# A DLRM tower on one core: one-hots of a table partly by tensor_tensor, layer one and the fourth feature group in another order, the split of W1 ahead of the last take

## The diff under test

Three things change. In tables 1 to 8, VectorE's one-hots 2, 5 and 8 of a table (18 in all) are built by a `tensor_tensor` whose second input is the row number broadcast over 512 columns. For batches 1 and 2 the last group of features (group 4) is turned inside layer one of the batch before, between the passes with `z_hi` and `z_lo`; for batch 3 group 3 is turned after layer one and the hidden layer of batch 2 is turned ahead of groups 4 and 5, with two dummy matmuls in place of one. Of the split of W1, the first half moves ahead of ScalarE's last take and both halves ahead of the copies of the first products, on both engines.

```diff
-                if t > 0:
+                if 0 < t and more:
                     turn_h1(t - 1)
...
                 turn_z(t)
-                if more:
+                if t < T - 2:
                     turn(t + 1, 3)
+                    turn_within(t + 1, 4)
                 l1(t)
-                if more:
+                if t == T - 2:
+                    turn(t + 1, 3)
+                    turn_h1(t)
                     for g in range(4, len(slots_of(t + 1))):
                         turn(t + 1, g)
...
# TensorE, l1
                         if t == T - 1 and n == 0 and z is z_hi:
                             turn_pairs(t, 1)
+                        if t < T - 2 and z is z_hi:
+                            turn(t + 1, 4)
...
# TensorE, turn_features
-                    dummies(1)
+                    dummies(2)
...
# VectorE, pick
-                    dve.tensor_scalar(onehot[0:n, chunk(k, i) % RING, :], ids_bc[0:n, k % RAW, :],
-                                      row_ids[c][0:n, i:i + 1], None, ALU.is_equal).then_inc(onehot_ready[0], 1)
+                    if k > 0 and i % 3 == 2:
+                        dve.tensor_tensor(onehot[0:n, chunk(k, i) % RING, :], ids_bc[0:n, k % RAW, :],
+                                          row_ids[c][0:n, i:i + 1].to_broadcast([n, B]), ALU.is_equal).then_inc(onehot_ready[0], 1)
+                    else:
+                        dve.tensor_scalar(onehot[0:n, chunk(k, i) % RING, :], ids_bc[0:n, k % RAW, :],
+                                          row_ids[c][0:n, i:i + 1], None, ALU.is_equal).then_inc(onehot_ready[0], 1)
...
# VectorE, product
-                products_out(dve, dve.tensor_copy, t, n, 0)
                 if t == 0 and n == 0:
...
                     split_w1(0)
+                products_out(dve, dve.tensor_copy, t, n, 0)
+                if t == 0 and n == 0:
                     wait_picked(dve, NK - 1)
                     split_w1(1)
...
# ScalarE, product
                 if t == 0 and n == 0:
+                    split_w1(0)
                     take_pick(NK - 1)
+                    split_w1(1)
                 products_out(act, act.copy, t, n, 1)
-                if t == 0 and n == 0:
-                    for half in range(2):
-                        split_w1(half)
```

More of the change, by code:

```diff
@@ L249, in dlrm_tower, with steps @@
         block = ctx.enter_context(nc.Block())
-        def steps(pick, turn, product, blocks, turn_z, l1, turn_h1, l2):
+        def steps(pick, turn, turn_within, product, blocks, turn_z, l1, turn_h1, l2):
             for k in range(NK):
@@ L289, in dlrm_tower @@
         ring_uses = []
-        steps(lambda k: None, lambda t, g: ring_uses.append(("features", t, g)), lambda t, n: None, lambda t: None,
+        steps(lambda k: None, lambda t, g: ring_uses.append(("features", t, g)),
+              lambda t, g: ring_uses.append(("features", t, g)), lambda t, n: None, lambda t: None,
               lambda t: ring_uses.extend(("z", t, n) for n in range(len(z_parts(t)))), lambda t: None,
@@ L584, in turn_features @@
                         pe.wait_ge(products_taken[who], t * JOBS)
-                    dummies(1)
+                    dummies(2)
                 turn(t, g)
-            steps(pick, turn_features, product, blocks, turn_z, l1, turn_h1, l2)
+            steps(pick, turn_features, nothing, product, blocks, turn_z, l1, turn_h1, l2)
             pe.wait_ge(y_ready, T)
@@ L720, in column @@
                                          accum_out=y[:, t:t + 1]).then_inc(y_ready, 1)
-            steps(pick, turn, product, blocks, turn_z, l1, turn_h1, l2)
+            steps(pick, turn, turn, product, blocks, turn_z, l1, turn_h1, l2)
         @block.scalar
@@ L822, in turn_h1 @@
                     act.copy(h1t_hi[:, part, :], ring_h1(t, n)).then_inc(h1t_hi_ready, 1)
-            steps(pick, turn, product, nothing, turn_z, l1, turn_h1, nothing)
+            steps(pick, turn, turn, product, nothing, turn_z, l1, turn_h1, nothing)
             act.wait_ge(y_turned, 1)
```

## The program it belongs to

```python
# dense: 512 x 128; 26 tables of 1000, 1250, 12500 or 125000 rows x 128, ids: 512 x 26
e = jnp.stack([tbl_0[ids[:, 0]], ..., tbl_25[ids[:, 25]]], axis=1)
T = jnp.concatenate([dense[:, None, :], e], axis=1)        # 512 x 27 x 128
Z = jnp.einsum('bnd,bmd->bnm', T, T)
z = Z[:, iu0, iu1]                                         # 351 pairs
h = jnp.concatenate([z, dense], axis=1)
h = jnp.maximum(h @ W_top1 + b_top1, 0.0)                  # 479 -> 512
h = jnp.maximum(h @ W_top2 + b_top2, 0.0)                  # 512 -> 256
y = h @ W_top3                                             # 256 -> 1
```

## The kernel as it stood

| | |
|---|---|
| Time, median of 3 runs | 126.64 us (125.93 to 127.18) |
| The profiled execution's own time | 125.94 us |
| Its span | 124.1 us |
| PE (TensorE matmul) busy | 110.7 us (89%) |
| DVE (VectorE) busy | 82.3 us (66%) |
| ACT (ScalarE) busy | 68.2 us (55%) |
| POOL (GpSimd) busy | 76.8 us (62%) |
| Granted TensorE clock | full in all slices |

### Its profile

One profiled execution on the slowest core, in us unless ns is written; L12 is line 12 of the kernel. 1 busy time (PEld: TensorE's weight loads), 2 busy tenths in 40 slices (PEclk: granted clock), 3 DMA queues, 4 the chain that ended last, 5 costly groups with the idle time before them and its releaser, 6 DMA issues.

```text
span 124.1 us, 1980 instructions
## 1 busy us (share of the span) xinstructions
PE 110.7 (89%) x683; PEld 92.1 (74%) x683; DVE 82.3 (66%) x194; ACT 68.2 (55%) x116; POOL 76.8 (62%) x80
## 2 busy tenths in 40 slices
PE   6979999999999997896958799995999896999992
PEld 6946565768878884895845799774999686997970
DVE  5493989999999994159957148970267851477321
ACT  4266267879999993198454265513283502464150
POOL 6688888888898888788787878787777700000000
PEclk9999999999999999999999999999999999999999
DMA  3899999999999995131121212121212200000000
GB/s 79 259 227 242 210 212 228 236 222 240 241 224 238 344 355 172 48 87 42 42 63 42 66 45 63 42 61 45 62 49 55 53 21 5 0 0 0 0 0 1
DMA packets 7145, 14.34 MB, mean 116 GB/s; under 512 B 1856, under 2 KB 3386, under 8 KB 7136
## 3 DMA queue, kind: packets, MB, share of 16 engines
q1 hardware_dynamic: 4816, 9.51, 31.2%
q0 software_dynamic: 2176, 4.46, 14.1%
q10 hardware_dynamic: 144, 0.26, 0.6%
HBM read 14.22 MB, written 0.00 MB: 115 GB/s over the span
## 4 chain that ended last, share of the span: by engine, by line
PE 45%; POOL 23%; DMA 11%; issue 9%; SPq 5%; ACT 3%; DVE 2%; POOLq 1%; DVEq 0%; ACTq 0%
POOL rows L392 23%; PE ps_g L450 23%; PE ps_g L481 10%; DMA ids_bc<-ids_by_table 9%; PE ps_h L527 4%; PE ps_t L464 3%; DMA rows<-tbl,ids_sb 3%; SPq L345 2%; SPq L343 1%; PE ps_g L558 1%; PE ps_g L527 1%; POOLq L62 1%; ACT feat L730 1%; DVE onehot L612 1%; SPq L353 1%
## 5 line engine op out<-in xcount | busy, mean ns | idle before, releaser
L392 POOL DMA_INDIRECT rows<-tbl,ids_sb x68 | 74.1, 1090 | 21.3 <-issue 19.8
L481 PE MATMUL ps_g<-feat 128*128 128x104 f32 x256 | 30.6, 275 | 5.7 <-ACT feat L401 3.6
L481 PEld LDWEIGHTS ps_g<-feat 128*128 128x128 f32 x256 | 29.4, 192 | 7.0 <-ACT feat L401 4.2
L612 DVE TENSOR_SCALAR onehot<-ids_bc,row_ids 125x512 fp32r<-125x512 int32 x69 | 30.4, 481 | 4.1 <-DMA ids_bc<-ids_by_table 4.1
L450 PE MATMUL ps_g<-onehot,table_hi 125*128 125x512 f32 x78 | 30.4, 404 | 1.1 <-ACT table_hi L740 0.8
L450 PE MATMUL ps_g<-onehot,table_lo 125*128 125x512 f32 x78 | 30.3, 408 | 0.3 <-DVE table_lo L620 0.3
L419 DVE COPY gram<-ps_g 27x208 f32<-27x208 f32 (+1 forms) x34 | 12.3, 363 | 20.6 <-PE ps_g L481 19.9
L419 ACT COPY gram<-ps_g 27x208 f32<-27x208 f32 (+1 forms) x34 | 10.7, 313 | 19.3 <-PE ps_g L481 19.1
L450 PEld LDWEIGHTS ps_g<-onehot,table_lo 125*128 125x128 f32 x78 | 14.6, 188 | 7.3 <-DVE table_lo L620 4.5
L450 PEld LDWEIGHTS ps_g<-onehot,table_hi 125*128 125x128 f32 x78 | 14.5, 188 | 5.0 <-ACT table_hi L740 1.2
L740 ACT CAST table_hi<-table 125x1024 fp32r<-125x1024 f32 (+4 forms) x11 | 10.6, 966 | 8.4 <-DMA table<-tbl 8.4
(11 more groups left out here) (92 smaller groups left out, 116.4 us busy)
## 6 DMA issues: line engine op xcount, KB each, us to landing
table<-tbl SPq DMA_DIRECT2D x6, 448.0 KB
ids_bc<-ids_by_table SPq DMA_DIRECT2D x8, 256.0 KB, 6.8
table<-tbl SPq DMA_DIRECT2D x2, 560.0 KB
rows<-tbl,ids_sb POOLq DMA_INDIRECT x68, 2.6
w1z_sb<-w1z SPq DMA_DIRECT2D x2, 512.0 KB, 7.9
w_sb<-w SPq DMA_DIRECT2D x1, 512.0 KB, 10.3
table<-tbl SPq DMA_DIRECT2D x6, 52.0 KB
table<-tbl SPq DMA_DIRECT2D x1, 280.0 KB
```

Source lines behind the costliest of these rows:

```text
L392: pool.indirect_dma_start(out=rows[:, t % 2, s, :], out_offset=None, in_=gathered_tables[s - 1], in_offset=bass.IndirectOffsetOnAxis(ap=id ...
L481: last = pe.matmul(ps_g[:, 2 * (n % 2) + q // BANK_QUADS, at:at + QROW], feat[:, t, b:b + QUAD, :].rearrange("p b f -> p (b f)"), feat[:, ...
L612: dve.tensor_scalar(onehot[0:n, chunk(k, i) % RING, :], ids_bc[0:n, k % RAW, :], row_ids[c][0:n, i:i + 1], None, ALU.is_equal).then_inc(on ...
```

## Measured

Run time went up by 5.3%.

The changed kernel takes 134.08 us (median of 5 runs, 132.43 to 135.97) against 126.54 us before (median of 5): a ratio of 1.053, 95% interval [1.047, 1.059]. Some executions of a kernel are slower than its others, so each ratio compares only the faster executions of both kernels (of the changed one 132.43 to 134.08 us), while the times are medians of all. The profiled execution took 135.13 us, 1.05 us above the median; its span is 133.3 us, 9.2 us more than before.

A forecast was written before the change was run, and what follows sets the result against it. It took VectorE and TensorE as full during the picks and TensorE as setting the pace after them. The terms +3.1 - 2.0 - 2.5 + 0.45, about -1 us, gave 125.6 us, between 123.4 and 128.0 us in 8 of 10 cases.

The forecast's parts named there:

- the picks: While VectorE is full, 18 one-hots by tensor_tensor, each 0.2 us longer, delay the picks: +3.1 us.
- the split of W1: Made while VectorE is idle, it no longer blocks VectorE for 2.36 us behind the first products: -2.0 us.
- the last turns of batches 1 and 2: Turned inside layer one, the last feature copy runs beside remaining matmuls, sparing TensorE waits of 1.25 and 1.31 us: -2.5 us.
- the order ahead of the last batch: Turns and hidden layer alternate on two buffers behind layer one: 0.45 us lost, net of the gather wait that disappears.
- The gathers hold up only 0.35 us: GpSimd's gathers may come quicker between fewer tensor_scalars, but only one TensorE turn waits for rows, 0.35 us.
- a rival: Tensor_tensors hold back GpSimd's gathers, picks grow 4 us or more, late gathers stop TensorE before the last batch: 128.3 us.

## Review

### Why the prediction was wrong

The prediction was 125.6 us, from a sum of four terms: the picks, the split of W1, the last turns of batches 1 and 2, and the order ahead of the last batch. The kernel took 134.08 us, 5.3% more than before.

**The main cause** is an effect that the sum had at zero. The new tensor_tensors of VectorE, with both inputs in SBUF, hold up GpSimd's indirect gathers. Beside the picks a gather went out every 2.26 us instead of every 1.65 us, so the last one was issued at 106.8 us instead of 98.2 us. TensorE, which before had been stopped by missing rows for 0.35 us, waited 4.6 us for them, and behind the longest wait of 3.15 us its granted clock fell to 0.50. With these tensor_tensors alone in the old kernel the time was 135.09 us (ratio 1.064). With their second input, the row numbers, in PSUM and everything else as changed, a gather went out every 1.53 us and the time was 127.23 us (ratio 1.004). So it is the second input read from SBUF that costs the 5%, and not the length of VectorE's work. This input was one column broadcast over 512; no run gave these one-hots a second input in SBUF without the broadcast, so whether the broadcast matters isn't shown.

The Trainium skill's page "SBUF — State Buffer", section "Who interferes with whom", says that a VectorE instruction with two SBUF inputs contends with a GpSimd instruction that reads SBUF, and one with at most one SBUF input outside the two-port modes doesn't. The pair of runs agrees: 2.26 us against 1.53 us per gather with the one operand moved. By that page a tensor_scalar in a two-port mode contends as well; here gathers beside tensor_scalars took 1.12 to 1.65 us against 0.94 us alone, but no run took those two apart from the low parts' tensor_tensors, which also read SBUF twice.

The spans of three traces, split at TensorE's first products of batches 0 and 2, show each step (us). The trace of the changed kernel is of its execution of 135.13 us, 1.05 us above its median:

| stretch | before | changed | changed, row numbers in PSUM | predicted difference |
|---|---|---|---|---|
| start to batch 0 (picks) | 50.12 | 53.46 | 53.29 | +3.1 |
| batch 0 to batch 2 | 36.33 | 38.47 | 31.71 | -4.5 |
| batch 2 to the end | 37.65 | 41.37 | 39.90 | +0.45 |
| span | 124.1 | 133.3 | 124.9 | -1 |

The 9.2 us between the first two spans are made of 3.3 us in the picks, 4.6 us given back ahead of batch 2, 4.6 us of waits for rows, 2.1 us of layer one at the lower clock behind the longest wait, 2.25 us for the order ahead of the last batch and 1.5 us at the lower clock behind it.

- **The picks, +3.1 us for 18 longer one-hots: right.** Measured +3.3 us, and +3.8 us with the new one-hots alone in the old kernel. VectorE was full, the new one-hot took 682 ns against 482 ns, and 18 times 0.2 us came out nearly whole.
- **The gathers hold up only 0.35 us, so they were left out of the sum: the step that failed.** The wait was read correctly, and that faster gathers would gain little follows from it. That slower ones would cost little does not: the turn that waited 0.35 us, in the last batch, had no slack, and with the new one-hots alone in the old kernel it waited 3.16 us. In the changed kernel the waits came already in batch 2. There the kernel before had issued the last gather of group 3 at 74.42 us and turned the group at 80.94 us; with 2.6 us from issue to landing, its median, that is an estimated 3.9 us of slack. That gather was now issued at 83.10 us, 8.7 us later: more than the slack, and 4.6 us of waits came of it. The prediction had this chain as a rival, in which the tensor_tensors hold back the gathers, but sized it at the 4 us by which the picks would grow and came to 128.3 us. In fact the pace of the gathers beside the picks went from 1.65 to 2.26 us each.
- **The early split of W1, -2.0 us, and the turn of group 4 inside layer one, -2.5 us: right, and then lost to waits.** With no waits for rows (row numbers in PSUM) the stretch from batch 0 to batch 2 lost 4.62 us: 2.10 us up to layer one of batch 0, where the split acts, and 1.17 and 1.35 us up to the products of batches 1 and 2. This is so although on VectorE only the first half of the split had moved ahead of the first copies: the second half comes behind the first of them, at 56.40 us in the changed kernel, takes 1.23 us, and TensorE waits for no copy there. In the changed kernel the same stretch grew by 2.14 us. The difference of 6.8 us is made of 4.6 us of waits and 2.1 us of layer one at half clock.
- **The order ahead of the last batch, +0.45 us net: mis-sized.** Measured without waits for rows, the stretch from batch 2 to the end takes 2.25 us more (39.90 against 37.65). In the changed kernel it takes another 1.5 us (41.37), with the clock at 0.57 from 112 to 116 us. From layer one to the products of the last batch it is 7.15 us instead of 4.49 us. Behind layer one each step of TensorE waits for another engine: the turn of the hidden layer for ScalarE's activation, that of group 4 for a copy of VectorE, that of group 5 for the low part of the hidden layer, the products for the copy of group 5. The estimate counted the ring of two buffers, but too little for this chain: from the turn of group 3 at the end of layer one to the products it is 4.25 us in the changed kernel (107.58 to 111.83). It also missed that the turn of group 3 had filled TensorE's wait for the high part of z; now 0.73 us stay open there.
- **The clock.** A gap can cost twice. In the changed kernel layer one took 5.49 us behind the wait of 3.15 us, with the clock at 0.50, and 3.35 us a batch earlier at full clock. The prediction had no term for this. The 1.5 us behind the gaps ahead of the last batch are not a cost of every execution: with the row numbers in PSUM the profiled execution had the same gaps and kept the full clock. Why is open.

What the parts are worth alone: the tensor_tensors +6.4% (135.09 us), the new orders with the early split nothing (ratio 0.9995), since their gain of 4.6 us ahead of batch 2 ends in 1.8 us of waits for gathers that come no earlier and in the slower order ahead of the last batch. In the full change the loss is a little smaller than with the tensor_tensors alone (1.053 [1.047, 1.059] against 1.064 [1.058, 1.071], intervals that just touch).

### What to carry to other kernels

Where GpSimd issues gathers all the time and TensorE uses the rows soon after, the gathers are a second path with little slack, here none in the last batch and an estimated 3.9 us for one group of the batch before it. A change on VectorE must be costed there too: read GpSimd's mean for one gather beside that instruction and alone, and count the operands in SBUF, not only the duration. A small wait for gathered rows says that faster gathers gain little; it says as well that this turn has no slack, and that any delay of its rows is passed on. If a tensor_tensor is wanted beside GpSimd, a small broadcast operand in a free PSUM bank is worth a try: the instruction took the same 0.68 us here, and the kernel went from 5.3% slower to within 1% of the old time.

### What the runs showed of the hardware

- An indirect gather on GpSimd took 0.94 us after the picks, 1.12 to 1.65 us beside tensor_scalars and the 256-column tensor_tensors of the low parts (20 to 48 us, kernel before), and 1.76 to 2.16 us with the 512-column tensor_tensors among them (from 26 us on, changed kernel).
- With the second input of these in PSUM, gathers took 1.02 to 1.56 us (23 to 50 us), and the tensor_tensor 0.68 us as before. The tensor_scalar right behind one took 0.55 us instead of 0.47 us in places, beside a gather; what lengthened it isn't shown.
- TensorE's granted clock fell to 0.50 behind the wait of 3.15 us in the changed kernel and behind that of 3.16 us with the one-hots alone, and layer one ran at 0.63 us a matmul instead of 0.39 us.
